# A decoder layer on one core: layer norm's reciprocal deviation moved behind the q, k, v projections for all four batches

## The diff under test

Batches 1 to 3 are now done as batch 0: VectorE subtracts the mean in its `ln1` step, ScalarE's `ln1n` steps and GpSimd's shift for the first layer norm are gone, and `rstd` is multiplied in by the rope products, by the copy of v's first part and by v's remainder. The copy and the remainder of v become two instructions, one for each tile. In VectorE's order batch 3's `ln1` moves from between `m.1` and `m.2` to between `zero.1` and `kt.10`.

```diff
     "ACT": """
-        xt.0 ln1n.1 sh.0 v.0 xt.1 tr.0 ... sh.2 ln1n.2 sh.3 v.1 w12.2 w12.3
+        xt.0 sh.0 v.0 xt.1 tr.0 ... sh.2 sh.3 v.1 w12.2 w12.3
...
-        ... s.16 s.17 ln1n.3 vm.2
+        ... s.16 s.17 vm.2
     "DVE": """
-        ... qk.2 m.0 vm.0 m.1 ln1.3 m.2 kt.6 kt.7 ... m.11 v.1 zero.1 kt.10 vm.1 kt.11 qk.4
+        ... qk.2 m.0 vm.0 m.1 m.2 kt.6 kt.7 ... m.11 v.1 zero.1 ln1.3 kt.10 vm.1 kt.11 qk.4
...
 def ln_rstd(n, b):                                   # GpSimd
-                if n == 0 and b == 2:
-                    eng.wait_ge(s["rope_ok"], 2)
-                    eng.wait_ge(s["v_mid"], 1)
+                if n == 0 and b >= 2:
+                    eng.wait_ge(s["rope_ok"], NT * (b - 1))
+                    eng.wait_ge(s["v_mid"], 2 * b - 3)
...
-                if n == 0 and b == 0:
+                if n == 0:
                     ins.then_inc(s["ln_rstd0"], 1)
                     return
...
 part == "v":                                         # ScalarE
-                    if b:
-                        act.copy(v_st[:, b % 2, :, :, 0, 0:DH], parts).then_inc(s["v_hi"], 1)
-                    else:
...
+                    act.wait_ge(s["ln_rstd0"], b + 1)
+                    for t in range(NT):
+                        ins = act.activation(v_st[:, b % 2, t, :, 0, 0:DH], parts[:, t], ACT.Identity,
+                                             scale=rstd[:, b % 2, 0, t:t + 1])
+                    ins.then_inc(s["v_hi"], 1)
...
 part == "ln1":                                       # VectorE
                     moments(b, 0)
+                    dve.wait_ge(s["ln_mv0"], b + 1)
+                    if b:
+                        dve.wait_ge(s["xnt_ps0"], b)
+                    for t in range(NT):
+                        ins = dve.tensor_scalar(xn1[:, t, :], res[:, NT * b + t, :], mv[:, b % 2, 0, t, 0:1], None,
+                                                ALU.subtract)
+                    ins.then_inc(s["ln_xn0"], 1)
...
 part == "v":                                         # VectorE
-                    if b:
-                        dve.tensor_tensor(parts, parts, v_st[:, b % 2, :, :, 0, 0:DH], ALU.subtract)\
-                            .then_inc(s["v_mid"], 1)
-                    else:
...
+                    for t in range(NT):
+                        ins = dve.scalar_tensor_tensor(out=parts[:, t], in0=parts[:, t],
+                                                       scalar=rstd[:, b % 2, 0, t:t + 1],
+                                                       in1=v_st[:, b % 2, t, :, 0, 0:DH], op0=ALU.mult, op1=ALU.subtract)
+                    ins.then_inc(s["v_mid"], 1)
...
 part == "qk":                                        # VectorE
-                    if n < NT:
...
-                    else:
-                        dve.tensor_tensor(rope_c[:]..., qk..., cos_b, ALU.mult)
-                        for a in range(2):
-                            ins = dve.tensor_tensor(rope_s[:, a], qk[:, 1 - a], sin_b[a], ALU.mult)
+                    dve.wait_ge(s["ln_rstd0"], n // NT + 1)
+                    r = rstd[:, n // NT % 2, 0, t:t + 1]
+                    dve.scalar_tensor_tensor(out=rope_c[:]..., in0=qk..., scalar=r, in1=cos_b,
+                                             op0=ALU.mult, op1=ALU.mult)
+                    for a in range(2):
+                        ins = dve.scalar_tensor_tensor(out=rope_s[:, a], in0=qk[:, 1 - a], scalar=r, in1=sin_b[a],
+                                                       op0=ALU.mult, op1=ALU.mult)
```

More of the change, by code:

```diff
@@ L64 @@
     "ACT": """
-        xt.0 ln1n.1 sh.0 v.0 xt.1 tr.0 tr.1 sh.1 vm.0 w12.0 w12.1 tr.4 tr.5 sh.2 ln1n.2 sh.3 v.1 w12.2 w12.3
+        xt.0 sh.0 v.0 xt.1 tr.0 tr.1 sh.1 vm.0 w12.0 w12.1 tr.4 tr.5 sh.2 sh.3 v.1 w12.2 w12.3
         mt.0 xt.2 w12.4 mt.1 vm.1 tr.8 tr.9 s.0 s.1 tr.12 tr.13 s.2 s.3 h.0 s.4 s.5 h.1 sh.4 s.6 w12.5 s.7 s.8 h.2 s.9
-        s.10 s.11 h.3 mt.2 w12.6 tr.16 tr.17 s.12 s.13 sh.5 s.14 h.4 s.15 ot.0 v.2 tr.20 tr.21 s.16 s.17 ln1n.3 vm.2
+        s.10 s.11 h.3 mt.2 w12.6 tr.16 tr.17 s.12 s.13 sh.5 s.14 h.4 s.15 ot.0 v.2 tr.20 tr.21 s.16 s.17 vm.2
         h.5 ln2n.0 s.18 s.19 t2.0 xt.3 s.20 h.6 xs.0 pt.0 sh.6 s.21 s.22 s.23 h.7 ln3n.0 mt.3 t3.0 tr.24 tr.25 sh.7
@@ L78 @@
     "DVE": """
-        ln1.0 ln1.1 qk.0 zero.0 qk.1 v.0 ln1.2 kt.2 kt.3 qk.2 m.0 vm.0 m.1 ln1.3 m.2 kt.6 kt.7 m.3 qk.3 m.4 m.5 m.6
-        m.7 m.8 m.9 m.10 m.11 v.1 zero.1 kt.10 vm.1 kt.11 qk.4 kt.14 kt.15 m.12 m.13 m.14 m.15 m.16 m.17 pv.0 m.18
+        ln1.0 ln1.1 qk.0 zero.0 qk.1 v.0 ln1.2 kt.2 kt.3 qk.2 m.0 vm.0 m.1 m.2 kt.6 kt.7 m.3 qk.3 m.4 m.5 m.6
+        m.7 m.8 m.9 m.10 m.11 v.1 zero.1 ln1.3 kt.10 vm.1 kt.11 qk.4 kt.14 kt.15 m.12 m.13 m.14 m.15 m.16 m.17 pv.0 m.18
         m.19 m.20 m.21 m.22 m.23 pv.1 qk.5 pv.2 kt.18 pv.3 on.0 kt.19 v.2 wo.0 kt.22 kt.23 ln2.0 m.24 m.25 vm.2 m.26
@@ L674, in _ @@
                     sin_b = [sin_t[:, t, a, None, :].broadcast_to([P, 2 * H, DH // 2]) for a in range(2)]
-                    if n < NT:
[L677 to L681, removed]
-                        for a in range(2):
-                            ins = dve.scalar_tensor_tensor(out=rope_s[:, a], in0=qk[:, 1 - a], scalar=r, in1=sin_b[a],
-                                                           op0=ALU.mult, op1=ALU.mult)
-                    else:
-                        dve.tensor_tensor(rope_c[:].rearrange("p a g i -> p (a g) i"),
-                                          qk.rearrange("p a g i -> p (a g) i"), cos_b, ALU.mult)
-                        for a in range(2):
-                            ins = dve.tensor_tensor(rope_s[:, a], qk[:, 1 - a], sin_b[a], ALU.mult)
+                    dve.wait_ge(s["ln_rstd0"], n // NT + 1)
+                    r = rstd[:, n // NT % 2, 0, t:t + 1]
+                    dve.scalar_tensor_tensor(out=rope_c[:].rearrange("p a g i -> p (a g) i"),
+                                             in0=qk.rearrange("p a g i -> p (a g) i"), scalar=r, in1=cos_b,
+                                             op0=ALU.mult, op1=ALU.mult)
+                    for a in range(2):
+                        ins = dve.scalar_tensor_tensor(out=rope_s[:, a], in0=qk[:, 1 - a], scalar=r, in1=sin_b[a],
+                                                       op0=ALU.mult, op1=ALU.mult)
                     ins.then_inc(s["rope_ok"], 1)
```

## The computation

```python
def _layernorm(x, axis=-1, eps=1e-05):
    m = jnp.mean(x, axis=axis, keepdims=True)
    v = jnp.var(x, axis=axis, keepdims=True)
    return (x - m) / jnp.sqrt(v + eps)

qkv = x @ Wqkv                    # x is the normalised input here
q, k, v = jnp.split(qkv, 3, axis=-1)
q, k = _rope(q, cos, sin), _rope(k, cos, sin)
...
x = x + _L0_attn_ref(_layernorm(x, axis=-1), L0_attn_Wqkv, L0_attn_Wo)
x = x + _L0_xattn_ref(_layernorm(x, axis=-1), ctx_2048, mask_BxS2_bk0)
x = x + _L0_ffn_ref(_layernorm(x, axis=-1), ...)
```

## The kernel as it stood

| | |
|---|---|
| median of 3 runs | 267.03 us |
| the profiled execution's own time | 266.84 us |
| its span | 265.1 us |
| TensorE matmul busy | 253.3 us (96%) |
| VectorE busy | 164.2 us (62%) |
| ScalarE busy | 170.7 us (64%) |
| GpSimd busy | 121.1 us (46%) |
| the chain that ended last | PE 70%, ACT 8%, issue 6%, DVE 5%, DMA 3%, POOL 2% |
| granted TensorE clock, mean | 0.997 |

### One profiled run, no edit

How to read it: one execution, slowest core, us unless ns; L and a number is a source line. 1 busy time by engine, 2 the same in 40 slices (tenths; PEclk the granted TensorE clock), 3 DMA queues, 4 the chain that set the end, 5 groups by cost and what they waited for, 6 DMA issues and landing times.

```text
span 265.1 us, 4767 instructions
## 1 busy us (share of the span) xinstructions
PE 253.3 (96%) x1757; PEld 203.1 (77%) x1760; DVE 164.2 (62%) x340; ACT 170.7 (64%) x287; POOL 121.1 (46%) x129
## 2 busy tenths in 40 slices
PE   7979899989999999999999999989999999999994
PEld 2557567868867878766888879878888887989884
DVE  4779866956966658757453765464644654554653
ACT  8496679899968999999998354258234452332220
POOL 4571936977968839695678157241220000000000
PEclk9999999999999999999999999999999999999998
DMA  7992000000002008000208600000000019800002
GB/s 231 322 403 100 1 1 4 0 5 1 2 0 79 5 6 274 2 4 0 84 23 251 163 0 4 0 0 4 0 0 0 2 41 246 232 0 0 2 1 79
DMA packets 11574, 17.07 MB, mean 64 GB/s; under 512 B 1616, under 2 KB 7952, under 8 KB 11552
## 3 DMA queue, kind: packets, MB, share of 16 engines
q1 hardware_dynamic: 11552, 16.77, 20.4%
HBM read 15.62 MB, written 1.08 MB: 63 GB/s over the span
## 4 chain that ended last, share of the span: by engine, by line
PE 70%; ACT 8%; issue 6%; DVE 5%; DMA 3%; POOL 2%; DVEq 0%; POOLq 0%; ACTq 0%
PE bank L822 23%; PE bank L933 12%; PE bank L835 11%; PE bank L986 4%; PE bank L876 4%; PE bank L829 3%; PE bank L900 3%; PE bank L862 3%; PE bank L855 2%; PE bank L880 2%; ACT q_t L526 2%; DMA comb_b<-comb_dram 1%; ACT q_t L525 1%; PE bank L857 1%; ACT prob L540 1%
## 5 line engine op out<-in xcount | busy, mean ns | idle before, releaser
L416 POOL TENSOR_TENSOR prob_lo<-prob,prob_hi 128x1536 f16<-128x1536 f32 x16 | 50.3, 3147 | 8.7 <-ACT prob_hi L547 8.7
L822 PE MATMUL bank<-x_hi,w_hi 128*128 128x512 f32 x112 | 45.6, 407 | 0.2
L822 PE MATMUL bank<-x_hi,w_lo 128*128 128x512 f32 x112 | 44.2, 395 | 0.0
L822 PE MATMUL bank<-x_lo,w_hi 128*128 128x512 f32 x112 | 44.1, 393 | 0.0
L804 DVE TENSOR_TENSOR h_lo<-h_c,h_hi 128x512 fp32r<-128x512 f32 x28 | 20.3, 731 | 27.2 <-ACT h_hi L590 27.2
L624 DVE TENSOR_REDUCE negm<-bank 128x2 f32<-128x512 f32 (+1 forms) x48 | 31.5, 685 | 5.0 <-PE bank L857 3.0
L933 PE MATMUL bank<-w_hi,h_hi 128*128 128x256 f32 x112 | 32.7, 292 | 0.5 <-DVE h_lo L804 0.5
L584 ACT ACTIVATE h_s<-bank 128x512 f32<-128x512 f32 x28 | 16.5, 595 | 24.7 <-PE bank L822 24.7
L933 PE MATMUL bank<-w_lo,h_hi 128*128 128x256 f32 x112 | 31.7, 283 | 0.0
L933 PE MATMUL bank<-w_hi,h_lo 128*128 128x256 f32 x112 | 31.6, 283 | 0.0
L590 ACT CAST h_hi<-h_c 128x512 fp32r<-128x512 f32 x28 | 17.2, 618 | 22.4 <-PE bank L933 14.0
(11 more groups left out here) (128 smaller groups left out, 534.6 us busy)
## 6 DMA issues: line engine op xcount, KB each, us to landing
w_raw<-w SPq DMA_DIRECT2D x3, 1792.0 KB, 8.5
comb_b<-comb_dram SPq DMA_DIRECT2D x8, 256.0 KB, 5.4
res<-x SPq DMA_DIRECT2D x4, 256.0 KB, 7.3
ctxt_s<-ctx_t SPq DMA_DIRECT2D x4, 256.0 KB, 6.1
ctx_s<-ctx SPq DMA_DIRECT2D x4, 256.0 KB, 6.2
out<-res SPq DMA_DIRECT2D x8, 128.0 KB, 3.4
comb_b<-comb_dram SPq DMA_DIRECT2D x4, 224.0 KB, 5.1
wqkv_s<-wqkv SPq DMA_DIRECT2D x1, 768.0 KB, 4.4
```

The lines of the kernel that those rows point to most:

```text
L416: eng.tensor_tensor(prob_lo[:, b % 2], prob[:, b % 2], prob_hi[:, b % 2], ALU.subtract)\
L822: ins = pe.matmul(dst, a(k), c(k), start=(k == 0 and i == 0), stop=(k == kt - 1 and i == 2))
```

## Forecast, written ahead of the run

In the first 100 us TensorE's fixed order with few gaps was taken to bound the kernel. 267.0 + 1.0 (centring step) + 0.3 (read of v) - 0.2 (maxima) = 268.1 us, range 267.0 to 269.2.

## Timing with the edit

About level: a run takes 0.36% more time than it did.

The changed kernel takes 268.10 us (median of 14 runs, 267.51 to 268.96) where the kernel before takes 267.02 us (median of 14 runs on the same chip). The ratio is 1.0036 with a 95% interval of 1.0027 to 1.0045: slower by 1.1 us.

The account below looks back on a forecast made before the run.

Parts of the forecast that it names:

- The large term: Batch 3's ln1 step on VectorE, ahead of batch 1's first k_t copy, shifts TensorE's order by 1.0 us.
- the small terms: ScalarE's halved read of v, entered as +0.3 us, and the maxima without the step between them, -0.2 us.
- The centring step in front of the k copy holds the transposes back by 1.0 us: VectorE, batch 3's ln1: k_t copy starts near 36.8 us, third transposes near 37.5 instead of 36.5.
- No later slack gives it back: TensorE after the third transposes: the 1.0 us shift stays, with no later slack seen to return it.
- the second term: ScalarE's halved read of v among steps TensorE waits for, batches 2 and 3: 0.2 to 0.4 us more.
- ScalarE's two-piece read of v costs 0.2 to 0.4 us in batches 2 and 3: ScalarE: halved read takes 0.85 us against 0.62 whole, among steps TensorE waits for; 0.2 to 0.4 us more.
- The maxima lose a 1.0 us step, worth perhaps 0.2 us: VectorE, early in the kernel: the 1.0 us step between the maxima goes, saving perhaps 0.2 us.
- The rope products add about 0.1 us each, mostly in gaps: Rope products with the deviation multiplied in: about 0.1 us longer each, mostly in gaps.
- What ScalarE and GpSimd no longer do ended no wait: ScalarE normalisations and GpSimd shifts that fall away ended no wait in the first 100 us.
- The strongest way to the other side, an earlier chain of maxima and 266.3 us: Maxima releasing batch 1's transposes end about 1 us earlier, ScalarE's lighter load adds: 266.3 us; faster overall 0.14.

## Review

### Why the prediction was right, and where its steps missed

The prediction was 268.1 us, a sum of +1.0 us for a lengthened step of VectorE ahead of a copy that TensorE waits for, +0.3 for ScalarE's longer read of v and -0.2 for earlier row maxima. The kernel takes 268.10 us, 1.08 us more than before. The large term was right in mechanism and size. That the sum meets the time to the hundredth is luck: the small terms measured +0.2 and -0.1 us in TensorE's start times, and late in the kernel a loss of 0.38 us and gains of 0.09 and 0.24 us, which the forecast did not have, nearly cancel.

The main cause of the measured outcome is where batch 3's centring stands in VectorE's order. The change puts the mean's subtraction behind statistics and aggregation, in a step ahead of the copy of k that frees a PSUM bank. That copy starts at 36.69 us instead of 35.58, TensorE's next four transposes start at 37.52 instead of directly behind the four at 36.05, and from there everything on TensorE is 0.98 us later. With the whole step put behind the next copies, and all the work of the change kept, the kernel took 267.03 us beside 267.14 us of the old one; with only the centring put there, 267.20 us.

- *The centring step in front of the k copy holds the transposes back by 1.0 us.* Held: 1.01 us of change in TensorE's start times across that place, of which 0.67 go away when only the two centring instructions are put behind the copies. The forecast had the copy at 36.8 and the transposes at 37.5; they were at 36.69 and 37.52. The step's length was estimated at 1.75 us and measured 1.60.
- *No later slack gives it back.* Held for this term: TensorE is 0.98 us late at 38 us, 0.97 at 64, and with the second term 1.24 at 118 and 1.23 at 260 us. In between it is not flat: at 223 us it is 1.47 us late, as a load that VectorE waits for landed later, and 0.33 us are given back among the expert products, where waits for VectorE are shorter. What shortens them is not shown.
- *ScalarE's two-piece read of v costs 0.2 to 0.4 us in batches 2 and 3.* This step missed in part. Batch 2 paid 0.22 us, at the transposes at 67.12 us that wait for ScalarE's copies. With v read in one instruction again, and batch 3's step behind the copies, the read was 0.10 us longer than in the old kernel, not 0.24, and 0.09 us were paid. Batch 3 paid nothing: its read is longer by the same 0.24 us (0.86 for 0.62), but ScalarE then had a wait for TensorE of 0.47 us, which shrank to 0.24. Whether the 0.2 us are in the kernel's time is not shown: with batch 3's step behind the copies and v still read in two pieces, TensorE lost them at the same place, and the median was 0.1 us under the old kernel's. The Trainium skill, VectorE: DVE Perf Modes, section "The TRN2 errata", says that ScalarE and VectorE operations that read SBUF pay a fixed cost for each instruction, so many small tiles pay it many times. The read of v here comes from PSUM, and the traces show a cost of the same form: with the deviation multiplied in, 512 elements took 0.72 us in one instruction and 0.86 us in two of 256.
- *The maxima lose a 1.0 us step, worth perhaps 0.2 us.* This step missed in size: TensorE came from 0.07 us late to 0.03 us early at the end of the maxima, 0.1 us. VectorE was up to 0.5 us ahead among the maxima (23.94 us for 24.45), but the rope products behind them then waited 0.43 us for TensorE's projection to q and k, where they had not waited before, and began at 25.05 us instead of 25.04. In the old kernel with only the statistics moved away from the maxima, the same wait of 0.43 us stood there, and TensorE was 0.21 us earlier at 32 us, 0.08 of it from the start.
- *The rope products add about 0.1 us each, mostly in gaps.* They add more, 0.18 us for a tile (0.75 us for 0.69, and twice 0.47 for 0.42), and no start time on TensorE shows it.
- *What ScalarE and GpSimd no longer do ended no wait.* Held: ScalarE, 1.0 us ahead at 68 us, stood 1.14 us for GpSimd's shift of the next layer norm instead of 0.17. With batch 3's step behind the copies and v of batches 2 and 3 read in one instruction (the second tile's own deviation left out), the kernel took 266.84 us, ratio 0.9990 with an interval of 0.9980 to 1.0000. So what is then left of the change, the 2.4 us less of ScalarE in it, is worth 0.2% at most.
- *The strongest way to the other side, an earlier chain of maxima and 266.3 us.* It did not come, for the reason under the maxima.

What had been seen too coarsely is which part of the step is paid. Put into the old kernel at the same place, statistics and aggregation alone did not lengthen the time (266.91 us beside 267.14): they take 0.95 us, the copy behind them holds TensorE for 0.15 us, and TensorE had come about as much earlier by the maxima. An expectation of 0.3 to 0.4 us more for that run was wrong. The larger part is the centring, which has to wait for the aggregation on VectorE itself: 0.67 of the 1.01 us. The Trainium skill, Perfetto Trace Analysis, section "Optimizing Scalar/DVE Operations", says that where Scalar or Vector are not saturated but cause bubbles on other engines, breaking up instructions may let work end sooner. Here a step of several instructions was broken up and its second part put behind the copies. In that the trace agrees: VectorE is busy 63% of the span, and with the step parted TensorE's transposes started at 36.79 instead of 37.52 us.

### What to carry to other kernels

Ask of every step that is moved or lengthened on a helper engine what stands directly behind it in that engine's order and who waits for that; 0.6 us of centring on an engine that is idle a third of the time cost 0.7 us here, and nothing that the time shows three places further on. Work taken from ScalarE, off the critical path, bought nothing here, as the next wait took it up: look for the next wait on that engine before counting its busy time as a gain. And read a small sum from the start times of one in-order engine, before against after: each jump has a cause of its own to look for, which need not be the change, as the later load at 222 us shows.

### What was not expected of the hardware

One profiled execution, that of the changed kernel with batch 3's step put behind the two copies of k, took 269.38 us where the median of its runs is 267.03. Its trace shows a late load of x for batch 1 and then a lower granted clock. On VectorE and TensorE:

```profile
8.44 0.75 DVE L602 BATCH_NORM_STATS2 stats<-res 128x6 f32<-128x256 f32 x2 [3.15 <-DMA res<-x]
...
15.11 1.09 PE L973 MATMUL bank<-ident,stk 128*128 128x128 f32 x8 [2.03 <-POOL stk L408]
...
16.04 3.58 PE L822 MATMUL bank<-wqkv_s,xt_s 128*128 128x512 f32 x4
```

The windows of 14 to 22 us, that kernel first and the changed kernel second (stretch, length, busy time of PE, PEld, DVE, ACT and POOL with counts, granted clock, DMA share, GB/s):

```profile
14.00:18.00 4.00, 2.89 (x11) 1.86 (x12) 3.33 (x11) 3.45 (x8) 3.40 (x5) 0.76 1.09 403
18.00:22.00 4.00, 3.01 (x15) 1.66 (x15) 1.91 (x4) 2.94 (x6) 1.43 (x3) 0.81 0.78 329
```

```profile
14.00:18.00 4.00, 3.77 (x20) 2.43 (x20) 2.94 (x11) 3.42 (x7) 2.52 (x5) 1.00 1.11 410
18.00:22.00 4.00, 3.23 (x28) 3.14 (x28) 4.00 (x9) 3.80 (x8) 2.58 (x3) 1.00 0.79 333
```

The x of batch 1 landed 1.7 us later (statistics at 8.44 instead of 6.71), TensorE waited 2.03 us for the first stacked q and k instead of 1.08, and then the granted clock had a mean of 0.76 and 0.81 over the next two stretches: four products of 512 columns took 3.58 us instead of 1.88, so for that time the clock was at the lower of its two levels, 1.2 GHz instead of 2.4. Against the kernel before, TensorE was 1.07 us late at 15 us and 2.7 us late at 25 us. So a load that was 1.7 us late became 2.7 us. In the kernel before, VectorE idles 1.12 us between those statistics and the rope products; in the changed kernel the centring takes part of that and 0.62 us are left. That the change makes such executions more frequent was not tried.
